# LSTM step: input products spread over both steps of a pair, gates reordered, one activation each

## The edit

The gates are taken in the order forget, tanh gate, input, output (`GATE_OF` maps their place to the rows of the weights). Each has its own activation and its own semaphores. The product of forget gate and cell is a VectorE operation by itself, and so is that of input gate and tanh gate. The input products of the first two gates for steps t+1 and t+2 are issued after an odd step t, those of the other two after an even step t; the halves of the banks of these two are exchanged, so that one product still writes 192 columns in a row. The waits of ScalarE on the products and on the hidden state of the step before are left out.

```diff
--- before.py
+++ after.py
@@ -44,6 +44,7 @@
 CHUNKS = ((0, 8), (8, 24), (24, 48), (48, 96))
 CHUNK = max(b - a for a, b in CHUNKS)
 LIN = 8
+GATE_OF = (1, 2, 0, 3)
 HIST = 16
 
 NTAP = 9
@@ -350,10 +351,13 @@
         steps_in = sem("steps_in")
         bias_ones = sem("bias_ones")
         cell_zero = sem("cell_zero")
+        f_done = sem("f_done")
         g_done = sem("g_done")
-        if_done = sem("if_done")
+        i_done = sem("i_done")
         o_done = sem("o_done")
-        if_act = sem("if_act")
+        f_act = sem("f_act")
+        g_act = sem("g_act")
+        i_act = sem("i_act")
         o_act = sem("o_act")
         prods_done = sem("prods_done")
         cell_done = sem("cell_done")
@@ -714,16 +718,15 @@
                         cast_part(k, i)
                 for t in range(W):
                     tt = W * p + t
-                    h = W * (t % 2)
+                    h, late = W * (t % 2), W * ((t + 1) % 2)
+                    act.wait_ge(f_done, tt + 1)
+                    act.activation(sig[:, 0, :], gate[0][:, h:h + W], ACT.Sigmoid).then_inc(f_act, 1)
                     act.wait_ge(g_done, tt + 1)
-                    wait(act, prods_done, tt)
-                    act.activation(gc[:, 0, :], gate[0][:, h:h + W], ACT.Tanh)
-                    act.wait_ge(if_done, tt + 1)
-                    act.activation(sig[:, 0:2, :], gates_all[:, 512:1536].rearrange("p (g m) -> p g m", g=2)[:, :, h:h + W],
-                                   ACT.Sigmoid).then_inc(if_act, 1)
+                    act.activation(gc[:, 0, :], gate[1][:, h:h + W], ACT.Tanh).then_inc(g_act, 1)
+                    act.wait_ge(i_done, tt + 1)
+                    act.activation(sig[:, 1, :], gate[2][:, late:late + W], ACT.Sigmoid).then_inc(i_act, 1)
                     act.wait_ge(o_done, tt + 1)
-                    wait(act, hid_done, tt)
-                    act.activation(sig[:, 2, :], gate[3][:, h:h + W], ACT.Sigmoid).then_inc(o_act, 1)
+                    act.activation(sig[:, 2, :], gate[3][:, late:late + W], ACT.Sigmoid).then_inc(o_act, 1)
                     act.wait_ge(cell_done, tt + 1)
                     act.activation(tcell[:, :], gc[:, 1, :], ACT.Tanh).then_inc(tanh_done, 1)
                     for k, at in ((2, 2), (3, 10)):
@@ -1094,11 +1097,12 @@
                     dve.wait_ge(later_in, 16 * 4)
                 for t in range(W):
                     tt = W * p + t
-                    dve.wait_ge(if_act, tt + 1)
-                    dve.tensor_tensor(prod[:, :, :].rearrange("p k n -> p (k n)"), sig[:, 0:2].rearrange("p k n -> p (k n)"),
-                                      gc[:, :, :].rearrange("p k n -> p (k n)"), ALU.mult).then_inc(prods_done, 1)
-                    dve.wait_ge(prods_done, tt + 1)
-                    wait(dve, tanh_done, tt)
+                    dve.wait_ge(f_act, tt + 1)
+                    dve.tensor_tensor(prod[:, 1, :], sig[:, 0, :], gc[:, 1, :], ALU.mult).then_inc(prods_done, 1)
+                    dve.wait_ge(g_act, tt + 1)
+                    dve.wait_ge(i_act, tt + 1)
+                    dve.tensor_tensor(prod[:, 0, :], sig[:, 1, :], gc[:, 0, :], ALU.mult).then_inc(prods_done, 1)
+                    dve.wait_ge(prods_done, 2 * (tt + 1))
                     dve.tensor_tensor(gc[:, 1, :], prod[:, 0, :], prod[:, 1, :], ALU.add).then_inc(cell_done, 1)
                     dve.wait_ge(o_act, tt + 1)
                     dve.wait_ge(tanh_done, tt + 1)
@@ -1403,28 +1407,37 @@
 
             def lstm(p):
 
-                def inputs(first):
-                    if first in [c for c, _ in CHUNKS]:
-                        k = [c for c, _ in CHUNKS].index(first)
-                        pe.wait_ge(xs_in[k], 64 * (p + 1))
-                    wait(pe, o_act, W * p + first)
-                    xin = xs[:, :, first:first + 2, :].rearrange("p j t f -> p t j f")
-                    for n, g in enumerate((2, 0, 1, 3)):
-                        w = slice(HID * g, HID * (g + 1))
-                        pe.matmul(gate[n], wa[:, w], xin, start=True, stop=False, skip_group_check=True)
-                        pe.matmul(gate[n], wb[:, w], xin, start=False, stop=False, skip_group_check=True)
-                        mm = pe.matmul(gate[n], bw[0:96, w], ones[0:96, :], start=False, stop=(first == 0), skip_group_check=True)
-                        if first == 0 and n != 1:
-                            mm.then_inc((g_done, None, if_done, o_done)[n], 1)
+                def inputs(first, last, gates):
+                    for k, (begin, _) in enumerate(CHUNKS):
+                        if first <= begin < last:
+                            pe.wait_ge(xs_in[k], 64 * (p + 1))
+                    xin = xs[:, :, first:last, :].rearrange("p j t f -> p t j f")
+                    for n in gates:
+                        w = slice(HID * GATE_OF[n], HID * (GATE_OF[n] + 1))
+                        at = W * ((first + n // 2) % 2)
+                        pre = gate[n][:, at:at + W * (last - first)]
+                        pe.matmul(pre, wa[:, w], xin, start=True, stop=False, skip_group_check=True)
+                        pe.matmul(pre, wb[:, w], xin, start=False, stop=False, skip_group_check=True)
+                        mm = pe.matmul(pre, bw[0:96, w], ones[0:96, 0:W * (last - first)], start=False, stop=(first == 0), skip_group_check=True)
+                        if first == 0:
+                            mm.then_inc((f_done, g_done, i_done, o_done)[n], 1)
+
+                def inputs_ahead(t):
+                    if t + 1 == W:
+                        return
+                    if t % 2 == 1:
+                        pe.wait_ge(g_act, W * p + t + 1)
+                        inputs(t + 1, t + 3, (0, 1))
+                    else:
+                        pe.wait_ge(o_act, W * p + t + 1)
+                        inputs(t + 1, min(t + 3, W), (2, 3))
 
                 def recurrence(t):
                     pe.wait_ge(hid_done, W * p + t)
-                    h = W * (t % 2)
-                    for n, g in enumerate((2, 0, 1, 3)):
-                        mm = pe.matmul(gate[n][:, h:h + W], whh[:, HID * g:HID * (g + 1)], hist[:, (t - 1) % HIST, :], start=False, stop=True,
-                                       skip_group_check=True)
-                        if n != 1:
-                            mm.then_inc((g_done, None, if_done, o_done)[n], 1)
+                    for n in range(4):
+                        h = W * ((t + n // 2) % 2)
+                        pe.matmul(gate[n][:, h:h + W], whh[:, HID * GATE_OF[n]:HID * (GATE_OF[n] + 1)], hist[:, (t - 1) % HIST, :],
+                                  start=False, stop=True, skip_group_check=True).then_inc((f_done, g_done, i_done, o_done)[n], 1)
 
                 def linear(g):
                     wait(pe, lin_added, W // LIN * p + g)
@@ -1439,12 +1452,12 @@
                     pe.wait_ge(later_in, 16 * 4)
                 pe.wait_ge(bias_ones, p + 1)
                 pe.wait_ge(steps_in, 32 * (p + 1))
-                inputs(0)
+                inputs(0, 2, (0, 1))
+                inputs(0, 1, (2, 3))
                 for t in range(W):
                     if t > 0:
                         recurrence(t)
-                    if t % 2 == 1 and t + 1 < W:
-                        inputs(t + 1)
+                    inputs_ahead(t)
                     if t % LIN == 0 and t > 0:
                         linear(t // LIN - 1)
                     point()
```

## The computation

```python
def step(carry, xg):
    h, c = carry
    g = xg + h @ W_hh.T
    i, f, gg, o = jnp.split(g, 4, axis=-1)
    c = jax.nn.sigmoid(f) * c + jax.nn.sigmoid(i) * jnp.tanh(gg)
    h = jax.nn.sigmoid(o) * jnp.tanh(c)
    return ((h, c), h)
```

## Where the time went without the edit

| | before |
|---|---|
| median of 3 runs | 5200.03 us (5195.97 to 5209.2) |
| the profiled execution | 5198.67 us, span 5196.8 us |
| TensorE products, share of the span | 52% |
| VectorE / ScalarE / GpSimd | 41% / 21% / 50% |
| recurrent products (L1424), 3040 instructions recorded | 672.5 us busy |
| input products (L1414 to L1416), 768 each | 807.3 us busy |
| first and last hidden state (L1105) | start at 279.9 and 4066.3 us |
| hidden states in the window from 250 to 700 us | 96 (first image) |
| hidden states from 560 to 580 us | 6 |

### Its profile

How to read it: one execution, slowest core, us unless ns; L and a number is a source line. 1 busy time by engine, 2 the same in 40 slices (tenths; PEclk the granted TensorE clock), 3 DMA queues, 4 the chain that set the end, 5 groups by cost and what they waited for, 6 DMA issues and landing times. The chain is left out here.

```text
span 5196.8 us, 51968 instructions
## 1 busy us (share of the span) xinstructions
PE 2687.1 (52%) x18800; PEld 2088.2 (40%) x18800; DVE 2125.5 (41%) x4209; ACT 1074.3 (21%) x2629; POOL 2579.9 (50%) x2614
## 2 busy tenths in 40 slices
PE   6867746664655656655655546665556531100102
PEld 4656624443555434444545324444555421100101
DVE  6632344543333555543333454543333442321322
ACT  4533322222211222212211122312212110000000
POOL 1000054554555545554555655554555657677574
PEclk9866756665655656655565656665565655555555
DMA  6410133421211243422111234422111311111111
GB/s 216 125 35 1 54 113 114 119 71 49 55 38 38 85 136 107 122 55 66 37 37 37 92 115 121 119 63 66 38 39 35 94 52 54 51 51 50 36 52 41
DMA packets 192841, 373.89 MB, mean 72 GB/s; under 512 B 59313, under 2 KB 89265, under 8 KB 192577
## 3 DMA queue, kind: packets, MB, share of 16 engines
q1 hardware_dynamic: 108632, 200.11, 12.6%
q0 software_dynamic: 82944, 170.04, 12.2%
q10 hardware_dynamic: 1008, 0.43, 0.0%
HBM read 265.15 MB, written 104.33 MB: 71 GB/s over the span
## 5 line engine op out<-in xcount | busy, mean ns | idle before, releaser
L576 POOL DMA_INDIRECT got<-sample_table,index x2592 | 2566.4, 990 | 2555.5 <-DVE red L854 1161.5
L1424 PE MATMUL gates<-hist,whh 128*128 128x96 f32 x3040 | 672.5, 394 | 428.1 <-DVE hist L1105 353.7
L1424 PEld LDWEIGHTS gates<-hist,whh 128*128 128x128 f32 x3040 | 611.6, 298 | 495.1 <-DVE hist L1105 407.6
L1245 PE MATMUL bank<-turned,wout 128*128 128x96 f32 x1728 | 344.8, 382 | 688.9 <-DVE x L867 345.0
L1245 PEld LDWEIGHTS bank<-turned,wout 128*128 128x128 f32 x1728 | 331.6, 294 | 704.8 <-DVE turned L861 486.1
L1098 DVE TENSOR_TENSOR prod<-sig,gc 128x192 f32<-128x192 f32 x384 | 135.4, 353 | 942.8 <-ACT sig L722 622.8
L852 DVE TENSOR_TENSOR got<-got,weight 128x1152 f32<-128x1152 f32 x288 | 388.1, 1348 | 260.1 <-DMA got<-sample_table,index 259.5
L936 DVE TENSOR_REDUCE mx<-gates 128x2 f32<-128x392 f32 x576 | 298.6, 555 | 450.5 <-remote 278.4
L1414 PE MATMUL gates<-xs,wa 128*128 128x192 bf16 x768 | 265.6, 346 | 274.5 <-ACT sig L726 152.1
L1352 PE MATMUL bank<-pt,v 98*18 98x128 f32 x4608 | 289.5, 351 | 206.1 <-issue 179.9
L652 ACT ACTIVATE pt<-gates 98x512 f32<-98x512 f32 x384 | 219.8, 595 | 492.2 <-remote 234.0
(11 more groups left out here) (134 smaller groups left out, 3337.0 us busy)
## 6 DMA issues: line engine op xcount, KB each, us to landing
kst<-k_parts SPq DMA_DIRECT2D x96, 441.0 KB
got<-sample_table,index POOLq DMA_INDIRECT x2592
qst<-q_parts SPq DMA_DIRECT2D x96, 288.0 KB
k_parts<-kp SPq DMA_DIRECT2D x24, 882.0 KB
k_parts<-kp SPq DMA_DIRECT2D x24, 588.0 KB
q_parts<-qp SPq DMA_DIRECT2D x24, 576.0 KB
sample_table<-tab SPq DMA_DIRECT2D x8, 1568.0 KB
q_parts<-qp SPq DMA_DIRECT2D x24, 384.0 KB
```

The lines of the kernel that those rows point to most:

```text
L576: pool.indirect_dma_start(out=got[:, uu % RING, n, :], out_offset=None, in_=tables[p], in_offset=bass.IndirectOffsetOnAxis(ap=at, axis=0)) ...
L1245: mm = pe.matmul(out_ps[n % 2][:, at:at + GN], wout[:, tap, :], turned[:, k % 2, tap, :], start=(tap == 0), stop=(tap == NTAP - 1))
L1424: mm = pe.matmul(gate[n][:, h:h + W], whh[:, HID * g:HID * (g + 1)], hist[:, (t - 1) % HIST, :], start=False, stop=True, skip_group_check= ...
```

## Forecast, written ahead of the run

No engine is full; the latency of the LSTM loop, on the path for 4 x 96 steps, sets the time. 43 us (first image) + 68 - 19 (later images) = 92 us less, 5108 us, range 5045 to 5168 us.

## Timing with the edit

The edit cost 0.87% of the run time.

The kernel became slower: 5242.66 us (median of 10 runs, 5221.02 to 5258.07) against 5194.91 us before (10 runs, 5183.38 to 5224.42), a ratio of 1.0087 with a 95% interval of 1.0064 to 1.0110. The forecast was 5108 us. The traced executions (5198.67 and 5231.6 us) differ by 33 of these 48 us; the other 15 us are in no trace.

What follows compares the result with a forecast made beforehand.

Steps and rivals of the forecast that it cites:

- the six input products as hidden: In every LSTM step, six input products run beside the tail of ScalarE and VectorE, nearly all of their time hidden.
- half a microsecond a step is saved at 1.2 GHz: LSTM steps at the lower clock: about 0.4 us from input products plus 0.15 us from sigmoid and product, together 0.55 us.
- The term for the joint activation and product: End of each LSTM step: a sigmoid and a product of 96 columns each instead of 192, about 0.15 us less.
- the first image gains 0.45 us a step: First image's LSTM, mixed clocks, mean step about 3.4 us: 0.45 us less in each of 96 steps, 43 us.
- 193 later steps gain 0.35 us each: Later images' LSTM steps without a sample unit on VectorE: perhaps 0.35 us less in each of 193, 68 us.
- late work in these stages: Later images' LSTM: much of the 5.3 us step is gathered samples and late TensorE instructions, which stay.
- a unit costs 0.2 us more: Later LSTM steps with a sample unit on VectorE: one more operation costs about 0.2 us in some 95 steps, 19 us.
- The rival given for a slower kernel: Later steps set by TensorE's late instructions; added waits and VectorE operations cost 0.3 us in 288 steps; about 5265 us; slower 0.06.

## Review

### Why the prediction was wrong

The forecast was 92 us less. The kernel took 48 us more.

**The main cause is what the forecast did not look at: the work that stands behind even steps.** It counted the six input products as hidden and saw only recurrent and input products on TensorE. But the output layer and the convolutions of even steps used to follow the recurrent products at once; after the change they follow input products that wait for the output gate's sigmoid, and so they run when the hidden state is already there. In the first image the 11 steps with an output layer went from 2.75 to 4.08 us. In the later images the 14 odd steps with a convolution went from 6.55 to 9.36 us, 39 us in all; in kernels that issue one of the nine gathers of each sample unit, where other waits are few, they went from 4.51 to 6.09 us. With nothing changed but that output layer and convolution were issued ahead of those input products, the kernel went from 0.87% slower than before to 0.37% faster (each measured against the kernel before on the same chip), 65 us. With only the order of the gates and the activations changed it was as fast as before (ratio 0.9988, 0.9962 to 1.0014); with only the split it was slower by 0.70%. So the order of issue is shown as the cause. It acts in two ways, by the place of that work on the path and by TensorE's clock, and how much of the 65 us belongs to each is open; in the first image 10 of the 33 us won back lie in output-layer steps.

**That half a microsecond a step is saved at 1.2 GHz: right.** Steps of 3.38 and 4.16 us both became 3.26 us. The term for the joint activation and product was 0.15 us and measured 0.11 us. At 2.4 GHz both kinds of step took 2.69 us before and 2.58 us after: there the twelve input products had cost nothing, and 0.11 us was all there was to gain.

**That the first image gains 0.45 us a step: wrong, 10 us in place of 43.** The step assumed that TensorE's clock would stay mixed. It was granted 0.59 to 0.67 of full speed before, and 0.50 in most of that stage after, with the longer output-layer steps on top. With the input products split and nothing else changed it was 0.50 for nearly the whole stage, with all else changed and the twelve input products left together it was 0.57 to 0.74. But one trace of a kernel isn't the rule: on another chip the same instructions of the changed kernel's first image were granted 0.50 to 1.00, and the stage took 292.8 us, 32 us less than the 325.2 us of before there. One rise that the trace of before shows came at the end of an unbroken run of twelve input products and the recurrent ones, as an output layer began. With output layer and convolution issued first, the clock was 0.59 to 0.88 in the same stage, and the stage took 280.6 us, 43 us less than before. That this is the size forecast is luck: the higher clock has a large part in it, and the forecast had none of that.

**That 193 later steps gain 0.35 us each: wrong.** The three later stages became 40 us longer. The gain itself was smaller: with one gather in place of nine, the 142 steps without unit, convolution or output layer gained 28 us, 0.2 us each, since even steps took 3.51 us on average before, and not the 4.16 us of the row that the forecast used. Against it stood, first, the same placement of output layers and convolutions. The second is the clock, which the forecast kept constant here too: windows inside the three stages were granted 0.58 to 0.61 in the kernel before and in the one with the order alone, and 0.54 to 0.57 in the changed kernel, in the one with the split alone and in the one with output layer and convolution first. The third is what comes with the gathers: steps over 6 us grew from 74 (639 us) to 83 (753 us), while all others together fell from 849 to 776 us. That the long steps grew because the short ones fell is not shown: the kernel with the order alone, on another chip, had 82 of them (725 us) and was as fast as before. With one gather in place of nine, so that most of those waits were gone, the later stages of the changed kernel were 1.5 us longer in all than those of the kernel before treated the same way, not 40; with output layer and convolution first they were 31 us shorter. The forecast had named late work in these stages, but kept it constant; it isn't.

**That a unit costs 0.2 us more: too large.** The 92 steps with a unit took 5 us more in all, 0.06 us each, and with one gather in place of nine their median went from 4.28 to 4.34 us.

**The rival given for a slower kernel** had TensorE's late instructions and the additional operations as its reason. Its first half is near to what the later images show; the second isn't, since the order and the activations alone cost nothing on balance.

What is not settled is how the gathers hold up a step. Instruction streams come over DMA queues in this trace (149 packets, 2.44 MB on one, 16 KB each). The Trainium skill, "Runtime: NRT & Kernel Launch", section "Instruction fetch mechanics", says that an engine fetches its instructions in blocks of 16 KiB by its own DMA queue and that crossing to the next block is mostly hidden; the size agrees with the packets. Whether these fetches waited behind gathers was not tried, and long steps are more frequent than packets on that queue: in one stretch of 200 us of the kernel after there were five such packets and twelve steps over 6 us. Nor do the packets pick out the long steps: in the LSTM stages of images two to four, 16 of the 83 steps over 6 us overlapped such a packet, and 33 of the 202 others.

### What to carry to other kernels

Before a wait is put into an engine's queue, list all that the queue holds behind it, at every place and not only in the common step: here output layers that had been free came onto the path, because they were issued after something that waits. Put work that can start at once ahead of work that waits for the end of the step. And where TensorE's clock moves between its two levels within a stage, or steps are held up beside gathers, read a gain per step at both levels and take it from the stage's mean, not from one clean step.

### What the runs showed of the hardware

- TensorE's granted clock was lower with the input products issued six at a time than with twelve together. Of windows of 300 and 400 us inside the LSTM stages of images two to four, six in two kernels with twelve together show 0.58 to 0.61, and nine in three kernels with six at a time show 0.54 to 0.57.
- Recorded busy time rises when the clock falls: 175 and 176 instructions in 40 us were 31 us busy at 0.63 and 36 us at 0.50.
- A step of the kernel before took 2.69 us at 2.4 GHz with or without twelve input products, and 4.16 or 3.38 us at 1.2 GHz.
- The clock can differ between executions of the same instructions. The changed kernel's first image, which has no gathers, took 313.6 us on one chip, and 292.8 us on another, in the kernel with one gather in place of nine; there it was granted 1.00 of full speed from 320 to 360 us.
- Eight of nine gathers left out went with LSTM stages of images two to four that were 112 to 130 us shorter (against the kernel before on the first chip), though an LSTM step itself waits for no gather; only the units do.
